# An attention and expert kernel: another order of its steps, and three more matmuls of ones ahead of the first expert

**Profile.** How to read it: one execution, slowest core, us unless ns; L and a number is a source line. 1 busy time by engine, 2 the same in 40 slices (tenths; PEclk the granted TensorE clock), 3 DMA queues, 4 the chain that set the end, 5 groups by cost and what they waited for, 6 DMA issues and landing times.

```text
span 153.8 us, 2391 instructions
## 1 busy us (share of the span) xinstructions
PE 143.9 (94%) x724; PEld 94.0 (61%) x724; DVE 122.0 (79%) x383; ACT 70.5 (46%) x125; POOL 57.4 (37%) x55
## 2 busy tenths in 40 slices
PE   6797698999969998999999999999999999999993
PEld 4565596777959874654656736556455475474452
DVE  6589998789577899789989898796697765865683
ACT  3577566536376471633643327344343362342220
POOL 4001985053230502065183447334433453333540
PEclk9999959999999999999999999999999999999997
DMA  2236690000000019900039900896000079701001
GB/s 71 71 92 196 197 202 4 0 0 0 4 0 0 0 67 238 239 20 0 0 82 240 231 8 9 205 239 136 0 0 4 11 198 230 154 0 36 2 0 38
DMA packets 14378, 12.39 MB, mean 81 GB/s; under 512 B 3868, under 2 KB 10268, under 8 KB 14364
## 3 DMA queue, kind: packets, MB, share of 16 engines
q1 hardware_dynamic: 14060, 12.15, 32.7%
q10 hardware_dynamic: 304, 0.07, 0.2%
HBM read 11.56 MB, written 0.66 MB: 79 GB/s over the span
## 4 chain that ended last, share of the span: by engine, by line
PE 53%; DVE 4%; issue 2%; ACT 1%; DVEq 0%
PE bank L850 52%; DVE probs L787 1%; DVE xo L821 1%; ACT sil L549 1%; PE bank L1076 1%; DVE sil L799 1%; DVE probs L777 0%; PE bank L966 0%; DVE sil L795 0%; DVE tmp L840 0%; PE bank L993 0%; DVE t L829 0%; DVEq L784 0%; DVE t L842 0%; DVEq L817 0%
## 5 line engine op out<-in xcount | busy, mean ns | idle before, releaser
L549 ACT ACTIVATE sil<-bank 128x512 f32<-128x512 f32 x63 | 37.7, 598 | 54.7 <-PE bank L850 53.1
L787 DVE TENSOR_TENSOR probs<-sil,bank 128x512 f32<-128x512 f32 x63 | 42.3, 681 | 16.7 <-ACT sil L549 16.5
L850 PE MATMUL bank<-zs,w_hi 128*128 128x512 f32 x128 | 54.0, 422 | 0.5 <-DVE probs L787 0.5
L850 PE MATMUL bank<-zs,w_lo 128*128 128x512 f32 x128 | 50.6, 396 | 0.0
L461 POOL TENSOR_TENSOR acc<-acc,xo 128x512 f32<-128x512 f32 x26 | 33.6, 1293 | 45.4 <-DVE xo L821 45.0
L850 PEld LDWEIGHTS bank<-zs,w_hi 128*128 128x128 f32 x128 | 24.1, 188 | 18.5 <-issue 10.5
L850 PE MATMUL bank<-probs,w_sb 128*64 128x512 f32 (+1 forms) x132 | 31.1, 592 | 0.0
L850 PEld LDWEIGHTS bank<-zs,w_lo 128*128 128x128 f32 x128 | 24.2, 189 | 4.1
L821 DVE TENSOR_TENSOR xo<-bank,dd 128x512 f32<-128x512 f32 x27 | 18.4, 683 | 0.8 <-PE bank L850 0.8
L850 PEld LDWEIGHTS bank<-probs,w_sb 128*64 128x64 f32 x132 | 8.2, 136 | 15.1 <-issue 12.8
L441 POOL TENSOR_TENSOR w_lo<-dd,w_hi 128x1024 fp32r<-128x1024 f32 x4 | 9.4, 2364 | 13.1 <-ACT w_hi L504 13.0
(11 more groups left out here) (124 smaller groups left out, 170.6 us busy)
## 6 DMA issues: line engine op xcount, KB each, us to landing
dd<-dispatch_rows SPq DMA_DIRECT2D x32, 256.0 KB, 5.2
dd<-in_L_ffn_w_dram SPq DMA_DIRECT2D x16, 128.0 KB, 2.8
x_sb<-in_x_dram SPq DMA_DIRECT2D x4, 128.0 KB, 2.2
w_sb<-in_L_ffn_w_dram SPq DMA_DIRECT2D x1, 512.0 KB, 4.5
out_dram<-t SPq DMA_DIRECT2D x7, 64.0 KB, 5.7
dispatch_rows<-dT SPq DMA_DIRECT2D x4, 32.0 KB
out_dram<-t ACTq DMA_DIRECT2D x1, 64.0 KB, 1.6
f_bias<-in_L_conv_bf_dram SPq DMA_DIRECT2D x2, 0.0 KB
```

Of the source, the lines that this page charges most:

```text
L549: nc.scalar.activation(sil[:, e % 2, :], h1_bank[e % 2][:], ACT.Silu).then_inc(sil_ok, 1)
L787: nc.vector.tensor_tensor(hid[:, e % HIDS, :], sil[:, e % 2, :], h2_bank[e % 2][:], ALU.mult).then_inc(hid_ok, 1)
L850: return nc.tensor.matmul(out_, lhsT, rhs, start=start, stop=stop)
```

**Starting point.**

| | before |
|---|---|
| time, median of 3 runs (lowest to highest) | 155.38 us (155.27 to 155.4) |
| the profiled execution's own time | 155.61 us |
| its span | 153.8 us |
| mean granted TensorE clock | 0.983 |
| PE (TensorE) busy | 143.9 us, 94% |
| DVE (VectorE) busy | 122.0 us, 79% |
| ACT (ScalarE) busy | 70.5 us, 46% |
| POOL (GpSimd) busy | 57.4 us, 37% |

**Task.**

```python
# x: (8, 16, 16, 64) f32: 8 images x 256 tokens of 64 channels
f, g, v = xf @ Wf + bf, xf @ Wg + bg, xf @ Wh + bh          # 64 -> 8
beta = softmax(einsum('bnd,bmd->bnm', g, f))
x = gamma[0] * (einsum('bnm,bmd->bnd', beta, v) @ Wo + bo) + x
t = layernorm(x)
t = x + softmax(t @ t.T / sqrt(64)) @ t                      # per image
z = layernorm(t)
p = softmax(z @ gate_w + gate_b)                             # 16 experts, top 2, renormed
out = t + sum_e dispatch[e] * ((silu(z @ w1[e]) * (z @ w2[e])) @ w3[e])
```

**Patch.** The list `PLAN` has another order of the steps of both attentions and of the experts among them. Three words `fill1` are new: each is a matmul of ones into bank 3, which waits until the second exponential of the scores of block 1 is there. One of the four words `fill0` has moved from behind `g_lo0` to the very front. `HELD` names pair 1 where it named pair 0, and pair 3 no longer.

```diff
--- before.py
+++ after.py
@@ -298,21 +298,21 @@
 
 
         PLAN = """
-            xT0 xT1 w_T0 fill0 w_in0 fill0 b_hi0 fill0 w_hi0 xs_lo0 w_lo0 xT2 xs_lo1 b_lo0 f0 xT3 f_lo0 xs_lo2
-            f1 xs_lo3 f_lo1 g0 g_lo0 fill0 g1 f2 f_lo2 f3 v0 v_add0 g2 w12_hi0 s0 g_lo1 f_lo3 g3 w12_hi1 g_lo2
-            w12_lo0 w12_lo1 v1 g_lo3 v2 v3 v_add1 v_add2 max0 s1 w12_hi2 w12_lo2 maxT0 s2 w12_hi3 v_add3 max1
-            max_lo0 s3 max2 max3 sT0 maxT1 wo0 maxT2 maxT3 oT0 max_lo1 sT1 o00 max_lo2 oT1 o0_den0 sT2 w12_lo3
-            o0_mult0 o0_add0 o01 max_lo3 bn10 oT2 var10 o0_den1 o0_mult1 eps10 o0_add1 bn11 yc0 var11 eps11 sT3
-            o02 o0_den2 y0 o0_mult2 yc1 y1 o0_add2 bn12 oT3 yT0 o03 o0_den3 var12 o0_mult3 yT1 eps12 sc0 o0_add3
-            sc1 bn13 yc2 var13 y2 ctx0 ctx_den0 eps13 ctx1 ctx_mult0 yc3 y3 ctx_add0 bn20 yT2 var20 ctx_den1
-            ctx_mult1 yT3 sc2 eps20 ctx_add1 zc0 z0 bn21 sc3 zT0 z_lo0 ctx2 lg0 var21 ctx_den2 lg_add0 top0
-            index0 gap0 E route0 eps21 ctx3 E E zc1 z1 rows0 E ctx_den3 ctx_mult2 E E ctx_add2 ctx_mult3 bn22
-            zT1 E var22 z_lo1 ctx_add3 eps22 zc2 E lg1 E E lg_add1 E top1 E E E E index1 z2 gap1 E route1 E E E
-            rows1 E zT2 bn23 var23 z_lo2 E E lg2 lg_add2 E top2 E index2 gap2 E E eps23 E zc3 route2 E E z3
-            rows2 E E zT3 E z_lo3 E lg3 E lg_add3 E top3 E E E index3 E E gap3 E E route3 E E E E E rows3 E E E
-            E E E E E E E E E E E E E E
+            fill0 xT0 xT1 w_T0 w_in0 fill0 xs_lo0 w_hi0 fill0 fill0 w_lo0 xT2 b_hi0 xs_lo1 b_lo0 f0 xT3 f_lo0
+            xs_lo2 xs_lo3 f1 f_lo1 g0 f2 g_lo0 f3 g1 f_lo2 g_lo1 w12_hi0 v0 g2 f_lo3 g3 w12_lo0 v_add0 v1
+            w12_hi1 g_lo2 s0 v_add1 max0 g_lo3 w12_lo1 v2 maxT0 w12_hi2 v3 s1 v_add2 v_add3 s2 s3 w12_hi3 max1
+            max_lo0 max2 w12_lo2 w12_lo3 sT0 maxT1 maxT2 wo0 max_lo1 oT0 sT1 max3 o00 max_lo2 oT1 o0_den0 maxT3
+            sT2 o0_mult0 o0_add0 bn10 o01 max_lo3 var10 o0_den1 oT2 o0_mult1 o0_add1 eps10 bn11 sT3 yc0 var11
+            eps11 yc1 o02 o0_den2 o0_mult2 y0 o0_add2 oT3 yT0 o03 y1 bn12 yT1 o0_den3 var12 o0_mult3 eps12 sc0
+            o0_add3 yc2 bn13 var13 sc1 ctx0 y2 eps13 yT2 ctx_den0 ctx_mult0 yc3 y3 ctx1 ctx_add0 bn20 yT3
+            ctx_den1 var20 sc2 sc3 eps20 zc0 ctx_mult1 z0 ctx_add1 bn21 zT0 ctx2 fill1 var21 fill1 z_lo0
+            ctx_den2 lg0 fill1 lg_add0 top0 index0 gap0 E route0 eps21 zc1 E ctx3 E rows0 z1 E zT1 ctx_mult2 E
+            ctx_den3 E ctx_add2 z_lo1 ctx_mult3 bn22 var22 E eps22 ctx_add3 E E lg1 E lg_add1 E top1 E E E
+            index1 zc2 E gap1 E route1 E E bn23 E z2 rows1 E zT2 var23 z_lo2 E E lg2 lg_add2 E top2 E index2
+            gap2 E E eps23 zc3 E route2 E E z3 rows2 E E zT3 z_lo3 E E E lg3 lg_add3 E top3 E index3 E E E E
+            gap3 E E E E E E route3 E E E rows3 E E E E E E E E E E E E E E E
             """
-        HELD = {0: 2, 3: 1, 4: 2, 7: 1}
+        HELD = {1: 2, 4: 2, 7: 1}
 
         def steps():
             for word in PLAN.split():
@@ -871,7 +871,9 @@
                     last.then_inc(xT_ready, 1)
                 if step == "fill":
 
-                    mm(bank[5][:], ones[:, 0:P], ones[:], True, True)
+                    if b == 1:
+                        pe.wait_ge(e1_ok[1], 2)
+                    mm(bank[3 if b else 5][:], ones[:, 0:P], ones[:], True, True)
                 if step == "w_T":
                     small_weights()
                 if step in ("f", "g"):
```

**Effect.** New time over old: 1.0061, so slower.

The changed kernel takes 156.5 us (median of 25 runs, 155.3 to 157.56), the kernel before 155.48 us in the same comparison; the ratio is 1.0061, with a 95% interval of 1.0038 to 1.0083. It is slower by 0.6%, where 154.5 us was forecast.

The account below looks back on a forecast made before the run. TensorE, busy 94% of the span, was taken to bound the kernel nearly everywhere. The terms -0.8 - 0.4 - 0.4 + 0.7 = -0.9 us took 155.4 to 154.5 us, with 153.2 to 156.2 us in 8 of 10 cases.

Parts of the forecast that it names:

- 0.8 of the 2.3 us is won: First attention: TensorE waits 1.5 us for v_sb and 0.8 us for neg_max; reordering was counted to win only 0.8 us.
- The wait for ln ahead of zT0: Ahead of the first expert, a 1.1 us wait; moving ctx_mult1 from in front of eps20 was to win about 0.4 us.
- Three new matmuls cost 0.7 us: Ahead of lg0: each new matmul pushes the next back by 0.24 us, three by 0.7 us, with no wait to hide them.
- The end of the plan and the last pairs keep their order: End of the plan and last pairs: order unchanged; the sum holds no term for them.
- the wait ahead of lg1: At lg1, a 0.4 us wait for t; one more expert in front of it should close it, winning 0.4 us.
- The clock, kept out of the sum: Before 20 us: a thinner stretch holding TensorE at its lower clock longer could give 156.4 us; slower by over 0.2%: chance 0.28.
- the granted clock of 0.76 from 20 to 25 us: Kernel before, 20 to 25 us, TensorE never idle: read as 1.2 us lost of 5.

**Why the prediction was wrong.**

**The main cause of the outcome.** Two things made the changed kernel slower. Between zT0, the step ahead of the experts, and lg2, the routing of the third block, the new order takes 1.4 us more than the old one, whichever order of the first attention stands in front of it. Ahead of zT0 it wins 1.6 us, but in about half of the executions 1.4 us of that is lost, in the traced case because TensorE falls to its lower clock from about 17 to 24 us. So the short executions come out level with the kernel before, and the long ones over 1 us slower:

| | zT0 starts at | zT0 to lg2 | lg2 to the end |
|---|---|---|---|
| kernel before, clock 0.983 | 45.52 us | 35.2 us | 73.1 us |
| changed kernel, short execution | 43.93 us | 36.6 us | 73.1 us |
| changed kernel, long execution | 45.36 us | 36.6 us | 73.0 us |
| old order of the first attention, new one behind it | 44.65 us | 36.6 us | 73.1 us |
| new order of the first attention, old one behind it | 46.02 us | 35.2 us | 73.1 us |

(The last row has a wait of 1.52 us at the seam of the two orders.)

**The long executions.** Twelve of 25 runs took 156.8 to 157.6 us, with spans of 154.7 to 155.5 us against 153.4 to 153.8 us in the others. In a traced long execution the granted clock was 0.5 (1.2 GHz) from about 17 to about 24 us, and in the 2 us before that TensorE had been busy for 1.07 us. The steps s1 to s3 took 2.91 instead of 1.67 us, and every step from sT1 on came 1.4 us late. With seven matmuls of ones placed in the idle time from 14 to 21 us, and the rest of the changed kernel kept, eleven of 12 runs took 155.23 to 155.5 us and none had a mean clock below 0.994. With the old order of the first attention and the new one behind it the spans of all six runs lay within 0.2 us of each other; with the new order of the first attention alone the split was there. For nine of the twelve long runs the mean clock (0.974 or 0.975) is that of the traced one. The other three have 0.988, and three short executions have 0.989: that these three are long by the clock is likely, as the added matmuls removed them too, but no trace shows where their clock fell. The Trainium skill, page "TensorE: Matmul & The Clock Gate", section "What's actually happening", says that the window of activity by which the hardware sets this clock is free-running and does not reset when a kernel starts. A split between executions of the same program agrees with that; no run here sets where the window lies, so this link is not shown.

**"0.8 of the 2.3 us is won" in the first attention.** The forecast expected the two waits of TensorE for v_sb (1.5 us) to go and the one for neg_max (0.8 us) to grow, and counted 0.8 us as won because the work of VectorE stayed the same. The waits did not fall in sum: v_sb fell to 0.7 us, neg_max grew to 1.1 us, and a wait for xs of 0.9 us ahead of sT0 came on top. So sT0 came only 0.3 us earlier (21.02 against 21.30 us). What was won came by a way that the forecast did not count: with max3 and maxT3 behind sT1, oT0 starts at 23.02 instead of 24.33 us and sT1 at 24.62 instead of 25.86 us. One wait of the kernel before explains 0.44 us of this. VectorE's scaling of wo started there at 23.57 us, within GpSimd's subtraction, and ended at 25.08 us, behind its end at 25.00 us, and the xs for which sT1 waited came next. In the new order it starts at 22.20 us, before the next subtraction, and takes 0.28 us instead of 1.51 us. GpSimd in the kernel before and in the short execution:

```profile
22.65 2.35 POOL L441 TENSOR_TENSOR w_lo<-dd,w_hi 128x1024 fp32r<-128x1024 f32 x1 [0.61 <-ACT w_hi L504]
22.49 2.35 POOL L441 TENSOR_TENSOR w_lo<-dd,w_hi 128x1024 fp32r<-128x1024 f32 x1 [0.23 <-ACT w_hi L504]
```

The wait for ln ahead of zT0 went from 1.1 to 0.7 us, as said. By zT0 the lead was 1.6 us where 1.2 us had been forecast. Both at a full clock, the new order of the first attention accounts for 0.7 us of it (43.93 against 44.65 us with the old one). That this is near the 0.8 us is luck, since the way there was another.

**"Three new matmuls cost 0.7 us, as TensorE has no wait to hide them in."** TensorE's busy time from zT0 to lg2 did grow by 0.73 us. But the matmuls themselves are cheaper than that: without them lg0 waited 0.26 us for zs, a wait that the forecast did not expect. With them left out the short spans were 153.1 to 153.3 us against 153.4 to 153.8 us, so they cost about 0.3 us.

**"The end of the plan and the last pairs keep their order", and so nothing else in the sum.** This is the step that failed for the short executions, which came out at about the same span as before rather than 0.9 us below it. From lg2 on it holds (73.1 us in both). But the forecast followed the plan up to lg1 and took the rest as it was, so from zT0 on it had 0.7 us for the matmuls less 0.4 us for the wait ahead of lg1, 0.3 us in all, and the runs showed 1.4 us. The wait ahead of lg1 is gone, as said, but waits of 0.24 us ahead of zT1 and 0.76 us ahead of zT2 are new. Together they account for TensorE's idle time, which grew from 0.42 to 1.06 us between zT0 and lg2; with the 0.73 us of busy time that is all of the 1.4 us. The windows from zT0 to lg2, before and after (busy us of PE, PEld, DVE, ACT and POOL, clock, DMA):

```profile
45.52:80.72 35.20, 34.78 (x169) 23.10 (x169) 30.91 (x118) 17.43 (x32) 11.84 (x10) 1.00 0.29 70
43.93:80.50 36.57, 35.51 (x171) 23.41 (x171) 32.27 (x119) 17.85 (x33) 11.82 (x10) 1.00 0.32 74
```

The larger wait is that of z2, the VectorE operation for which zT2 waits, which had moved behind route1, four experts later. It ran at 76.64 us beside two additions on GpSimd and took 1.44 us, where it took 0.54 us before. At 0.42 us, its time with no GpSimd operation beside it, it would have ended at 77.06 us, before TensorE came free for zT2 at 77.37 us (an estimate from these traces). So it is what ran beside it, and not the later place by itself, that cost the time. With z2 moved back, beside the seven matmuls of ones, three of five runs took 154.5 to 154.7 us, where that kernel without the move takes 155.4 us.

**The clock, kept out of the sum.** This is the step that failed for the long executions. The forecast named it as the strongest way to end slower, at 156.4 us, and put it at nothing in the sum. Its mechanism, a thinner stretch that holds TensorE at the lower level longer, is what the traces show: about 7 us in the long execution, from about 17 to 24 us, against 3.4 us, from 19 to 22.4 us, in the kernel before. That the median is 156.5 us does not confirm the 156.4 us. That price adds 1.2 us of lost clock and 0.7 us for the matmuls to 154.5 us, which already contains the 0.7 us (without it: 155.7 us), and the median happens to lie between the two groups.

The forecast also read the granted clock of 0.76 from 20 to 25 us as 1.2 us already lost in the kernel before. That reading was wrong. By its mean clock (0.984 to 0.989) the kernel before has a lower clock in most executions and pays almost nothing for it: all of these spans but one are 153.4 to 153.9 us, and at a full clock they are 153.3 to 153.8 us. At 0.975 and 0.976 they were 153.8, 153.8 and 154.0 us; only two runs, at 0.974 and 0.985, had spans of 155.1 and 155.6 us. The old order of the first attention at a full clock waits instead, 0.60, 0.53 and 0.46 us ahead of sT0, maxT1 and sT1, and starts sT1 at 25.71 us, where the same steps at the lower clock started it at 25.86 us. The new order has 0.91 us of idle time ahead of sT0, and there the lower clock set the work back by 2.0 us (that wait and the 1.1 us by which sT0 came later). So part of what the change won at the front is the cushion under which the clock had been free. The longer time at the lower clock is the other part. Mean clocks of 0.974 to 0.976 came in nine of 25 runs of the changed kernel and in four of 25 runs of the kernel before that were measured beside the experiments, four longer ones of 158.5 to 160.5 us left out. How much of the difference is the cushion and how much the longer time is not separated.

Two more things stay open. Single runs of several of these kernels, the kernel before among them, took 1 to 7 us more than their fellows at clocks between 0.94 and 1.0, and are not explained. And nothing separates the late start of s0 from the fill0 that was taken out from between g0 and g1: either may be what thins TensorE's work from 15 to 18 us.

**What to carry to other kernels.**

Where a profile shows TensorE at its lower clock and never idle, look at an execution at full clock before counting that as lost time: here the waits behind it (0.60 and 0.53 us) had simply been filled. A reorder that packs a stretch tighter should be judged on many executions, with the span and clock of each, since one profile of a kernel that splits shows only one of its kinds. And a plan has to be compared word by word to its end: one VectorE operation moved by four experts met GpSimd's additions there and gave back nearly half of what the front had won (0.76 of 1.6 us).

**What the runs showed of the hardware.**

The same program had its TensorE clock fall or not, with TensorE's starts from 7.7 to 17.7 us equal within 0.1 us: maxT0 started at 17.64 us in the execution that kept its clock and at 17.70 us in the one that lost it. Before that they differed by up to 0.5 us (second group of transposes at 6.70 and 7.17 us).

A VectorE multiplication of 128x256 elements with both operands in SBUF took 0.42 us alone and 1.44 us beside GpSimd additions, whose operands lie in SBUF too. GpSimd's timeline of the changed kernel (short execution):

```profile
75.10 2.69 POOL L461 TENSOR_TENSOR acc<-acc,xo 128x512 f32<-128x512 f32 x2 [3.46 <-DVE xo L821]
```

The multiplication started at 76.64 us and ended at 78.08 us, 0.29 us behind the second addition (75.10 + 2.69 = 77.79 us). The Trainium skill, page "SBUF — State Buffer", section "🔬 SBUF: two separate sides", says that a VectorE operation with two SBUF inputs and a GpSimd operation that reads SBUF share a pair of ports as an exclusive lock, held for the whole instruction. This trace agrees: the operation ended right behind the addition, while a VectorE operation with one operand in PSUM kept its 0.67 us beside the same additions (at 76.05 us). In the kernel before, z2 took 0.54 us and ended 0.28 us behind an addition (72.00 and 71.72 us).

The scaling of wo, a VectorE operation on 128x128 elements in SBUF with one tensor as input, did the same beside GpSimd's subtractions: 0.28 us where it started before one, 1.51 and 2.00 us where it started within one, ending 0.08 and 0.09 us behind it (the third is the long execution, where GpSimd's ended at 25.21 us).

```profile
22.20 0.28 DVE L648 TENSOR_SCALAR wo_aug<-wo_aug,gamma_c 128x128 f32<-128x128 f32 x1
23.57 1.51 DVE L648 TENSOR_SCALAR wo_aug<-wo_aug,gamma_c 128x128 f32<-128x128 f32 x1
23.30 2.00 DVE L648 TENSOR_SCALAR wo_aug<-wo_aug,gamma_c 128x128 f32<-128x128 f32 x1
```
